# Moving the input load of the convolution branch from the start of a round to its middle

**Profile.** One profiled execution on the slowest core, in us unless ns is written; L12 is line 12 of the kernel. 1 busy time (PEld: TensorE's weight loads), 2 busy tenths in 40 slices (PEclk: granted clock), 3 DMA queues, 4 the chain that ended last, 5 costly groups with the idle time before them and its releaser, 6 DMA issues. The chain is left out here.

```text
span 1570.1 us, 16424 instructions
## 1 busy us (share of the span) xinstructions
PE 1324.2 (84%) x5549; PEld 659.5 (42%) x5549; DVE 824.0 (52%) x1249; ACT 715.6 (46%) x982; POOL 493.6 (31%) x556
## 2 busy tenths in 40 slices
PE   0654555899989998999979998999899978997986
PEld 0222323354535453454535454545345433543442
DVE  4963663756565555735475556545574435354232
ACT  3333323624755455633762465545563345334223
POOL 0023118330652137120732056213622173304200
PEclk9877677999999999999999999999999997998997
DMA  6204004310350017010531036001601061104001
GB/s 212 81 18 150 0 27 156 119 54 1 121 208 28 27 42 272 18 50 0 186 142 53 0 109 219 27 27 43 231 8 47 8 239 30 54 0 161 27 0 54
DMA packets 63457, 127.59 MB, mean 81 GB/s; under 512 B 7840, under 2 KB 40624, under 8 KB 63280
## 3 DMA queue, kind: packets, MB, share of 16 engines
q1 hardware_dynamic: 49680, 92.23, 16.7%
q0 software_dynamic: 12288, 34.68, 6.6%
q10 hardware_dynamic: 1440, 0.05, 0.1%
HBM read 75.48 MB, written 51.45 MB: 81 GB/s over the span
## 5 line engine op out<-in xcount | busy, mean ns | idle before, releaser
L657 PE MATMUL c_ps<-u,out_w 128*128 128x512 f32 x512 | 225.0, 595 | 3.4 <-DVE u L1258 3.4
L513 PE MATMUL c_ps<-xn,in_w 128*128 128x512 f16 x512 | 197.1, 385 | 13.4 <-DVE xn L1123 13.4
L514 PE MATMUL c_ps<-xn,in_w 128*128 128x512 f16 x512 | 197.0, 385 | 0.0
L515 PE MATMUL c_ps<-xn,in_w 128*128 128x512 f16 x512 | 196.9, 384 | 0.0
L513 PE MATMUL a_ps<-decay,in_w 128*128 128x512 f16 x256 | 107.3, 419 | 75.4 <-ACT rows_sb L790 64.8
L1448 POOL DMA_INDIRECT rows<-rows_sb,idx_a x128 | 139.1, 1086 | 36.1 <-issue 29.1
L873 ACT ACTIVATE rt<-c_ps,out_b 128x512 f32<-128x512 f32 x64 | 44.0, 687 | 231.7 <-PE c_ps L657 231.7
L657 PEld LDWEIGHTS c_ps<-u,out_w 128*128 128x128 f32 x512 | 95.9, 190 | 120.2 <-issue 112.5
L1346 POOL TENSOR_TENSOR rs<-gv,cst 128x4 f32<-128x4 f32 (+1 forms) x11 | 14.7, 1333 | 403.7 <-DVE gv L1064 393.0
L1372 POOL DMA_INDIRECT yg<-y_rows,idx_c x128 | 127.8, 998 | 38.1 <-issue 37.5
L1266 DVE TENSOR_TENSOR x<-x,rt 128x512 f32<-128x512 f32 x64 | 44.3, 692 | 161.7 <-ACT rt L873 161.7
(11 more groups left out here) (189 smaller groups left out, 2376.0 us busy)
## 6 DMA issues: line engine op xcount, KB each, us to landing
xp<-rows SPq DMA_DIRECT2D x16, 1092.0 KB, 7.9
xa<-in_x SPq DMA_DIRECT2D x8, 2048.0 KB, 10.2
y_rows<-xp SPq DMA_DIRECT2D x16, 1024.0 KB, 4.4
x<-in_x SPq DMA_DIRECT2D x32, 512.0 KB, 4.6
out<-x SPq DMA_DIRECT2D x32, 512.0 KB, 3.1
xn<-in_in_w SPq DMA_DIRECT2D x1, 2048.0 KB, 7.6
rows<-rows_sb,idx_a POOLq DMA_INDIRECT x128, 2.6
yg<-y_rows,idx_c POOLq DMA_INDIRECT x128, 2.9
```

The lines of the kernel that those rows point to most:

```text
L513: nc.tensor.matmul(out, w[:, 0, kt, cols], hi[kt], start=kt == 0, stop=False)
L514: nc.tensor.matmul(out, w[:, 0, kt, cols], lo[kt], start=False, stop=False)
L515: mm = nc.tensor.matmul(out, w[:, 1, kt, cols], hi[kt], start=False, stop=kt == KT - 1)
L657: mm = nc.tensor.matmul(c_ps[c_bank(use)][:, :], out_w[:, kt, m * P:(m + 1) * P], u[:, kt, :], start=kt == 0, stop=kt == KT - 1)
```

**Starting point.**

- median of 3 runs: 1575.07 us (1572.48 to 1576.0)
- the profiled execution: its own time / its span: 1571.91 us / 1570.1 us
- mean granted clock of TensorE: 0.928
- busy: PE / DVE / ACT / POOL: 1324.2 / 824.0 / 715.6 / 493.6 us (84 / 52 / 46 / 31%)
- busy share of the 16 DMA engines, plain and indirect queue: 16.7% and 6.6%
- xa<-in_x: 8 transfers of 2048 KB: 10.2 us median from issue to landing
- y_rows<-xp: 16 transfers of 1024 KB: 4.4 us median
- x<-in_x (the pieces of x1): 32 transfers of 512 KB: 4.6 us median
- xp<-rows: 16 transfers of 1092 KB: 7.9 us median

**Task.**

```python
# branch 1, per batch image (N = 1024 tokens, 2 heads, state size 8)
xz = silu(einsum('oc,bchw->bohw', in_proj_w, gn(x)) + in_proj_b)
x_ssm, res, gate = split(xz, 3, axis=1)
xf = silu(depthwise_conv3(x_ssm) + dw_b)
dbc = einsum('oc,bcn->bon', dbc_w, xf) + dbc_b        # dt, B and C of the scan
y = unpermute(selective_scan(permute(xf), permute(dbc), A, D))
y = y * silu(gate) + res
x = x + silu(einsum('oc,bchw->bohw', out_proj_w, y) + out_proj_b)
# branch 2
x = x + einsum('oi,nihw->nohw', weight, gn(x)) + bias
```

**Modification.** In rounds 1 to 6 the load of the next image's input is issued in `mix`, behind the store of the first head's scan result, in place of `front`. Round 0 has no scan, and its load (image 1) stays in `front`. No other engine's instructions change.

```diff
@@ -438,7 +438,7 @@
             def front(a, b, c):
-                if a is not None and not (isinstance(a, int) and a == NB - 1):
+                if isinstance(a, int) and a == 0:
                     load_xa(a + 1)
 
             def store_y(b, h):
@@ -452,6 +452,8 @@
             def mix(a0, b, c):
                 if b is not None:
                     store_y(b, 0)
+                if a0 is not None and b is not None:
+                    load_xa(a0)
 
             def tail(a0, a, b, c):
                 if b is not None:
```

**Effect.** Run time stayed within half a per cent, up by 0.21%.

| | kernel before | changed kernel |
|---|---|---|
| median, 11 runs each | 1573.19 us (1570.35 to 1576.0) | 1576.21 us (1573.44 to 1579.51) |
| the profiled execution: span | 1570.1 us | 1571.6 us |
| mean granted clock of TensorE | 0.928 | 0.926 |

The ratio is 1.0021 with a 95% interval of 1.0012 to 1.0030: the change makes the kernel slower by 3.3 us (1.9 to 4.7).

The account below looks back on a forecast made before the run. It took TensorE's round-start wait, behind ScalarE's eviction and a normalisation waiting for x1, to stay. 0 to 3 us gained at the fronts and 0 us lost in the middle took about 1 us off 1575.07: 1574.0 us, within 1569.5 to 1578.0.

Parts of the forecast that it names:

- Removing the load frees next to nothing at the start of the round: Round starts: the load is its queue's last transfer, so moving it shortens only the last x1 piece, 0 to 0.5 us a round.
- A gain of 0 to 3 us: Fronts of the rounds: summed gain over the six moved loads, off TensorE's path.
- The load's own reader never waits: Statistics L1033: start 23.7 us after the load's new place in round 1, the tightest, leaving 3.4 us.
- The bound: Moved load's landing: slowest 15.9 us, with a 1 MB store ahead (4.4 us) 20.3 us, against 23.7 us in round 1.
- 0 us lost in the middle: Behind the first head's store: the six moved loads cost 0 us, with nothing on an engine added or removed.
- The strongest other side: Middle of rounds: late load or slowed second-head work, about 1 us each in six rounds, 1581 us; slower by over 0.2%: 0.13.
- The sum: Whole kernel: 0 to 3 us gained at the fronts, 0 us lost in the middle, about 1 us off 1575.07.

**Why the prediction was wrong.**

The main cause: in round 1 the moved 2 MB load runs beside the start-up of GpSimd's third cross-partition maximum (PARTITION_ALL_REDUCE, which scales the last weights), on which VectorE and TensorE wait. Between GpSimd's change of configuration (MODIFY_POOL_CONFIG) and the start of the maximum there were 6.0 us with idle transfer engines and 8.8 us with the load beside it. TensorE's wait behind it grew from 8.40 to 11.08 us, the stretch from the first head's store to the second head's in round 1 from 52.6 to 55.7 us, and the kernel from 1573.19 to 1576.21 us (ratio 1.0021, interval 1.0012 to 1.0030). With only round 1's load moved the ratio was 1.0018 (1.0008 to 1.0028). With only round 1's load put back to the start of its round it was 0.9991 (0.9982 to 0.9999), and with all six loads in the middle but round 1's held until the maximum was taken 0.9996 (0.9987 to 1.0005).

- **Removing the load frees next to nothing at the start of the round: right, as far as the runs show.** The prediction read that the load is issued at 793.28 us, after TensorE's wait for the x1 piece had ended. TensorE's idle time ahead of the branch's projections at the round starts was 64.8 us in total before (waits released by ScalarE's eviction) and 66.6 us after, and the mean granted clock stayed (0.928 and 0.926). A gain of 0 to 3 us was put in the sum. The kernel with only the five later loads moved was 1.4 us faster by its ratio, with an interval of 0.2 to 2.8 us (its median was 0.8 us lower), so a small gain may be there, but no row shows where.
- **The load's own reader never waits: right.** The bound was 20.3 us of landing against 23.7 us of room in round 1. Measured, it landed 10.7 us after its issue, and the statistics began at 220.46 us, 15.6 us later. VectorE's only wait for this load is still that of the prologue.
- **"0 us lost in the middle": wrong, and this is the step that failed.** In its sum the prediction asked only who reads the moved data and gave no term to what a transfer slows beside it. The row of the kernel before stood in the trace: PARTITION_ALL_REDUCE at 205.53 us with 6.31 us of "issue" ahead of it, VectorE idle 5.00 us for it and TensorE 8.40 us behind that. The moved load was issued at 194.19 us and landed at 204.9 us, over most of that start-up (197.8 to 206.6 us in the changed kernel). That step is worth the 3.1 us by which the stretch grew.
- **The strongest other side: near the mechanism, wrong in its place and size.** It named a late landing or slowed second-head work, about 1 us in each of six rounds, 1581 us. No landing was late. What was slowed does belong to the second head's scan, but it is GpSimd's start-up and not the work as such, and it stands in round 1 alone: 3.1 us there, and with the five later loads moved without it the kernel was no slower than before (ratio 0.9991).
- **The sum: 1 us off was forecast, 3.3 us (1.9 to 4.7) were added.** The term "lost in the middle" was 0 and measured 3.1 us. The time itself, 1576.21 us, lay within the range of 1569.5 to 1578.0. That is no merit of the sum, whose sign was wrong: the range was wide enough to hold a loss as well as a gain.

The Trainium skill, GPSIMD Engine Reference, section 2.1 (Instruction dispatch), says that the first call to a freshly loaded GpSimd kernel pays a code load of about 6 us, measured as the gap of 5.95 us from MODIFY_POOL_CONFIG to the operation, less the wait for an event, with no instruction of its own in the profile. The trace of the kernel before comes close, with 6.0 us inside an idle time marked "issue". The wait for the input, which ended at 200.94 us, lies inside these 6.0 us and is not taken off, as the start-up goes on during such a wait: the second maximum started at 185.78 us, 0.14 us after its input was ready (181.23 + 4.41 = 185.64). With a 2 MB transfer beside it this case's runs measured 8.8 and 8.9 us, so that figure holds here for quiet transfer engines only. By the same section such code can be brought by DMA. That the start-up is this code load is a reading of the two together and not shown by a row, as no queue of the trace records such a transfer. In 192 to 208 us the kernel before has packets of one queue alone, those of the store:

```profile
q1 hardware_dynamic: 1040, 1.05, 18.7%
```

So the runs show that the start-up slows with other transfers. Whether the two meet in the transfer engines, at the memory or on the way is open, and was not tried.

The start-ups of the first two maxima cost nothing. In the kernel before these maxima, at 17.76 and 185.78 us, waited 16.03 and 16.48 us for VectorE's w_max, so their start-up was over before their input came. Only the third has its input ready (200.94 us) long before its code can run (205.53 us), and so only there does a slower start-up reach TensorE.

**What to carry to other kernels.**

Before a transfer is moved into a "quiet" stretch, list the idle times marked "issue" in that stretch, above all ahead of a GpSimd operation that follows a change of its configuration: they are not free time. Here one of them grew from 6.31 to 8.99 us with a load beside it, and idle transfer engines had kept it short. A pipeline's first rounds hold work that the steady rounds don't, so a move has to be judged in each of them. Here holding one load behind one semaphore, some 10 us longer, took the whole loss away, and its reader still had room: the load landed at 207.32 + 7.8 = 215.1 us and its statistics began at 220.82.

**What the hardware showed beyond that.**

- The start-up of the cross-partition maximum took 5.6 to 6.0 us with idle transfer engines, 8.8 to 8.9 us with a 2 MB load beside it, and 9.8 us with a second one of 2 MB right behind. An estimate from the changed kernel: the load ran beside 7.1 us of the start-up (197.8 to 204.9 us) and 1.65 us were left when it had landed, so 6.0 - 1.65 = 4.35 us of quiet start-up were done in 7.1 us, a rate of 0.61. With transfers beside all of it that makes 6.0 / 0.61 = 9.8 us, which is what the kernel with two loads then measured. This is one rate tried on one further kernel.
- The way back to ordinary operations, behind a second change of configuration, costs about as much: 7.09 us ahead of GpSimd's next operation in the kernel before, 9.11 us with a 2 MB load held until then beside it. Around the third maximum, of 0.38 us, GpSimd stands still for over 13 us.
- The prologue of the kernel before holds a way back that is slow already. Behind the first maximum GpSimd's next operation stood 10.71 us at "issue", while the transfer engines were 98% busy at 368 GB/s, and VectorE waited 10.58 us for it:

```profile
28.85 1.05 POOL L1346 TENSOR_TENSOR rs<-gv,cst 128x4 f32<-128x4 f32 x1 [10.71 <-issue]
...
29.93 0.17 DVE L1075 COPY norm<-rs 128x4 f32<-128x4 f32 x1 [10.58 <-POOL rs L1346]
```

The operation's input was ready at 18.86 + 0.16 = 19.0 us. What holding those transfers back would give at the end was not tried.
